# A row of expert probabilities, spread to all partitions: expert first in place of token first

### What does this kernel compute?

```python
h = _L0_tok_ref(x, L0_tok_w, L0_tok_b)                       # top 525 of 750 tokens
h = h + _L0_attn_ref(_layernorm(h), Wq, Wk, Wv, Wo, proj)    # linear attention
h = h + _L0_ffn_ref(_layernorm(h), w_router, ...)

# in _L0_ffn_ref, E = 4, cap = 262
probs = jax.nn.softmax(jnp.einsum('bnc,ec->bne', x, w_router), axis=-1)
gate, idx = jax.lax.top_k(jnp.swapaxes(probs, 1, 2), cap)
# the chosen tokens go through w1, softmax attention (12 heads of 16) and gelu, then w2,
# each expert with its own number of channels; the outputs are weighed with gate
```

### What does the change do?

The row lies in memory as 4 experts x 525 tokens in place of 525 tokens x 4 experts. The probabilities get a tile of their own, `prob`, with the experts ahead of the tokens of a partition; the store to DRAM writes one piece of 5 floats for each expert and partition, the spread itself is the same, and each comparison reads 525 neighbouring floats in place of every fourth.

```diff
-        prow = fk_nd[0:TP, 0:K * E].rearrange("p (k e) -> p k e", e=E)
+        prow = fk_nd[0:TP, 0:K * E].rearrange("p (e k) -> p e k", e=E)
...
-        pr = sb("pr", [TP, 3, TT, E])
+        pr = sb("pr", [TP, 2, TT, E])
+        prob = sb("prob", [TP, E, TT])
...
-                        sp.dma_start(prob_row.rearrange("a (p t) -> (a p) t", t=TT * E),
-                                     pr[:, 2, :, :].rearrange("p t e -> p (t e)")).then_inc(q["prob_out"], 16)
+                        sp.dma_start(prob_row.rearrange("a (e p t) -> p (a e) t", e=E, t=TT),
+                                     prob[:, :, :]).then_inc(q["prob_out"], 16)
...
-                        dve.tensor_tensor(pr[:, 2, :, :], pr[:, 0, :, :],
+                        dve.tensor_tensor(prob[:, :, :].rearrange("p e t -> p t e"), pr[:, 0, :, :],
                                           lg_s[:, 2, :].unsqueeze(2).to_broadcast([TP, TT, E]),
                                           ALU.mult).then_inc(q["prob"], 1)
...
-                                go(dve.scalar_tensor_tensor(out=place().bitcast(BF16)[:, 0:K], in0=prow[:, :, e],
-                                                            scalar=pr[:, 2, t, e:e + 1], in1=tie[:, t, :],
+                                go(dve.scalar_tensor_tensor(out=place().bitcast(BF16)[:, 0:K], in0=prow[:, e, :],
+                                                            scalar=prob[:, e, t:t + 1], in1=tie[:, t, :],
                                                             op0=ALU.subtract, op1=ALU.is_gt,
                                                             accum_out=rank2[:, t, e:e + 1]))
...
-                        link(dve.tensor_tensor(gate[:, :, :], chosen[:, :, :],
-                                               pr[:, 2, :, :].rearrange("p t e -> p e t"), ALU.mult))
+                        link(dve.tensor_tensor(gate[:, :, :], chosen[:, :, :], prob[:, :, :], ALU.mult))
```

### What did one profiled run look like?

The page is one execution under the profiler, slowest core; times in us unless marked ns, Lnnn a source line. Parts: engine busy times, 40 slices in busy tenths (PEclk is TensorE's granted clock), DMA queues, the critical chain, the costliest instruction groups (busy, mean ns, idle before and its releaser), DMA issues. The chain is left out here.

```text
span 2015.4 us, 25766 instructions
## 1 busy us (share of the span) xinstructions
PE 1413.1 (70%) x9552; PEld 960.6 (48%) x9552; DVE 1048.1 (52%) x3123; ACT 603.2 (30%) x1497; POOL 424.6 (21%) x283
## 2 busy tenths in 40 slices
PE   0005636798768876897859877897769876883697
PEld 0004425555545554655635556555545654553445
DVE  3742083555635662656536663566355563666181
ACT  0001203153314512253314512351315431450244
POOL 4751322211203121301203120401212120310000
PEclk9996557589676977598756977598758966697779
DMA  3615009000640019001730027001910065000500
GB/s 118 162 57 82 9 27 151 11 2 27 102 76 3 28 35 144 2 8 37 113 50 2 27 58 121 2 10 36 141 22 1 27 95 82 3 9 19 81 1 10
DMA packets 84339, 100.32 MB, mean 50 GB/s; under 512 B 12561, under 2 KB 77693, under 8 KB 83366
## 3 DMA queue, kind: packets, MB, share of 16 engines
q1 hardware_dynamic: 78298, 89.16, 25.5%
q0 software_dynamic: 4608, 4.66, 0.8%
q10 hardware_dynamic: 1300, 4.70, 0.6%
HBM read 70.21 MB, written 27.32 MB: 48 GB/s over the span
## 5 line engine op out<-in xcount | busy, mean ns | idle before, releaser
L1273 DVE TENSOR_REDUCE mxh<-ps 105x1 f32<-105x263 f32 x960 | 357.4, 423 | 348.8 <-PE ps L769 343.1
L769 PE MATMUL ps<-sk,sa 112*105 112x263 bf16 x960 | 296.8, 391 | 131.8 <-DMA sk<-part_d 106.6
L984 ACT ACTIVATE pT<-ps 105x263 f32<-105x263 f32 x960 | 306.5, 397 | 195.2 <-PE ps L794 193.0
L769 PEld LDWEIGHTS ps<-sk,sa 112*105 112x105 bf16 x960 | 135.7, 161 | 275.9 <-issue 147.8
L794 PE MATMUL ps<-sa,sk 115*105 115x263 bf16 x960 | 231.0, 316 | 12.4 <-ACT pT L984 6.8
L621 PE MATMUL ps<-yT_nd,w_s 96*128 96x263 f32 (+3 forms) x640 | 205.7, 487 | 19.7 <-ACT gT_w L885 14.9
L1238 DVE SCALAR_TENSOR_TENSOR unread<-fk_nd,pr,tie 105x525 bf16<-105x525 f32 x160 | 180.3, 1194 | 18.8 <-issue 17.4
L611 PE MATMUL ps<-ident,xn 105*96 105x105 f32 x160 | 27.0, 329 | 210.5 <-PEq L1317 177.1
L621 PEld LDWEIGHTS ps<-yT_nd,w_s 96*128 96x128 f32 (+3 forms) x640 | 143.1, 231 | 64.3 <-issue 21.1
L794 PEld LDWEIGHTS ps<-sa,sk 115*105 115x105 bf16 x960 | 124.1, 137 | 89.1 <-ACT pT L984 77.8
L808 PE MATMUL ps<-pT,va 105*32 105x263 f32 x1920 | 141.2, 414 | 5.2 <-ACT pT L984 5.2
(11 more groups left out here) (155 smaller groups left out, 1816.9 us busy)
## 6 DMA issues: line engine op xcount, KB each, us to landing
pq<-part_d SPq DMA_DIRECT2D x56, 197.2 KB, 6.6
pk<-part_d SPq DMA_DIRECT2D x56, 197.2 KB, 8.5
sa<-part_d SPq DMA_DIRECT2D x56, 197.2 KB, 6.5
sk<-part_d SPq DMA_DIRECT2D x56, 197.2 KB, 7.7
part_d<-work SPq DMA_DIRECT2D x48, 197.2 KB, 6.2
fk_nd<-prob_row SPq DMA_DIRECT2D x8, 861.3 KB, 5.2
part_d<-gT_w SPq DMA_DIRECT2D x24, 197.2 KB, 5.9
part_d<-pT SPq DMA_DIRECT2D x24, 197.2 KB, 8.6
```

The costliest lines, as they stand in the source:

```text
L769: pe.matmul(ps[0:TP, a_bank["s1", item], 0:n], sa[0:SK, h, cols(t)], sk[0:SK, h, W2C * half:W2C * half + n], start=True, stop=True).then_i ...
L984: act.activation(pT[:, n % 2, i % GH, W2C * half:W2C * (half + 1)], ps[0:TP, a_bank["s2", 2 * i + half], 0:W2C], ACT.Exp, scale=DH ** -0.5 ...
L1273: dve.tensor_reduce(mxh[:, h, t, half:half + 1], ps[0:TP, a_bank["s1", item], 0:W2C - half], AX.X, ALU.max).then_inc(q["s1_free"], 1)
```

### How long did it take before?

| what | before |
|---|---|
| time, median of 3 runs | 2015.78 us (2013.12 to 2024.49) |
| span of the profiled execution | 2015.4 us |
| TensorE matmul busy | 1413.1 us (70%) |
| VectorE (DVE) busy | 1048.1 us (52%) |
| ScalarE (ACT) busy | 603.2 us (30%) |
| GpSimd (POOL) busy | 424.6 us (21%) |
| mean DMA rate | 50 GB/s |

### What was expected?

The prediction took DVE's 20 comparisons at the head of each round to hold back everything up to attention; about 7 us sooner in each of eight rounds, 56 us in all, gave 1959 us, range 1938 to 1985.

### Faster or slower?

Faster: a run takes 3.2% less time than it did.

The changed kernel takes 1957.02 us in the median of four runs (1940.24 to 1970.87), against 2014.45 us for the kernel before (2007.49 to 2024.49). The ratio is 0.9675 with a 95% interval of 0.9601 to 0.9749. The profiled execution has a span of 1945.8 us, near the lower end of its runs, where that of before had 2015.4 us; the two profiles are therefore 69.6 us apart, more than the medians (57.4 us). The ratio counts only runs in the faster state and leaves out the run of 1970.87 us, so that it is lower than the quotient of the two medians.

A forecast was written before the change was run, and what follows sets the result against it.

The forecast's parts named there:

- What one comparison saves: DVE's 20 comparisons opening each round: about 0.37 us saved each, somewhat more if neighbours overlap, 7.4 to 8.6 us a round.
- What reaches the end: From the first comparison to attention's start on TensorE: front moves forward about 7 us in each of eight rounds, 56 us.
- The subtractions between: Line 1131's subtractions, queued behind fifteen comparisons in seven rounds: the first can start about 6 us sooner, ScalarE's half being ready.
- The strongest way to the other side: Transfers between 969 and 1027 us, limited by their own traffic and other waits, keep attention's start; time about 2018 us.
- The store in smaller pieces: Probabilities stored in 420 pieces of 20 bytes, not 105 of 80: a microsecond or two where exposed, before the first comparisons.

### Why was the prediction right?

The main cause of the gain is that each comparison reads its 525 probabilities from neighbouring floats and no longer from floats 16 bytes apart: its median duration fell from 1147 to 760 ns, and 20 of them stand at the head of each of eight rounds. From the first comparison to the masked input the eight rounds took 249.1 us in sum before and take 188.4 now. With the reading alone changed the kernel took 1951.94 us; with everything but the reading changed it took 2006.15 us, beside 2011.86 us for the kernel before. With comparisons that read every second float, 8 bytes apart, they took 761 ns and the kernel 1958.03 us.

A rival that those times alone would leave is the TensorE clock, whose mean granted share was 0.763 in the profile before and 0.782 after. It can't account for most of the gain: two executions close in clock, 2003.33 us at 0.771 before and 1966.5 at 0.772 changed, are still 37 us apart, and the stretch from the first comparison to the masked input, which is 60.7 us shorter in sum, took the same 249.1 us with the old reading at 0.63 and at 0.66. Whether the change has a part in the higher clock of the whole is open.

The forecast was 1959 us and the measured time 1957.02. Step by step:

- **What one comparison saves.** The forecast took the speed of another instruction of the same kind, which compares 750 neighbouring floats in 995 ns, scaled it to 697 ns for 525, and subtracted that from the 1.07 us between two starts: 0.37 us at least. Two starts are now 0.69 us apart (fifteen lie between 1133.74 and 1144.04 us), so 0.385 us are saved. The like operation in the same profile was the right guide, but the closeness of the figure is partly luck, because two slips cancelled. The comparison takes 760 ns and not 697: rows of 131, 525 and 750 elements took 349, 760 and 995 ns, which lie on a straight line of about 1.04 ns an element with about 0.21 us besides (an estimate from these three), so that time does not shrink in proportion to length. And a whole duration was subtracted from a distance between starts, though neighbours overlap by about 0.08 us. Duration against duration (1147 and 760 ns) gives the same saving, 0.387 us.
- **What reaches the end.** The forecast moved the whole front of a round, from the comparisons to the start of attention, by about 7 us in each of eight rounds, 56 us in all. In the profiles the masked input is ready 7.4 to 7.7 us sooner in each round, and attention starts sooner by 60.1 us in sum over the rounds, 7.5 us in the mean (by 1.0 to 12.6 in single rounds, since the transfers between vary). For the last round the forecast read 20.18 us of comparisons with nothing beside them. That row left out the first comparison, which made 23.1 us in all, and GpSimd did run beside that one: its addition began 0.05 us earlier, and the comparison took 3.02 us in place of 1.15. Neither slip touched the sum, which took 7 us for this round as for the others; it was 7.4.
- **The subtractions between.** The forecast had the first one start about 6 us sooner, because ScalarE's part was ready by then. It starts 5.7 us sooner (10.3 us into the round in place of 16.0), and ScalarE is ready at 8.3 to 8.8 in the four rounds whose first comparison is not held up. In the round of the profile after, the square that it waits for ends 8.3 us behind the first comparison (1133.74):

```profile
1141.47 0.60 ACT L916 ACTIVATE pT<-ps 96x526 f32<-96x526 f32 x1
```

  This was a near thing: with comparisons over 131 tokens only, DVE waits there for ScalarE, up to 4.45 us in the round looked at, and of 66 us less DVE work 31.8 us arrived at the masked input (39.8 us by the medians of the times).
- **The strongest way to the other side** was that the transfers ahead of attention, limited by their own traffic, would hold attention where it was. Its premise agrees with the trace, its conclusion does not: from the masked input to attention the DMA engines are full (a share of 1.01 and 1.03 in one round before and after), and that stretch keeps its length, 345.4 us in sum over the rounds before and 346.0 after. But its start hangs on the comparisons, so a full stretch moved forward unshortened.
- **The store in smaller pieces** was put at a microsecond or two where it is exposed, from no row. Its landing took 1.9 us in place of 1.4 (median of eight, before and after):

```profile
prob_row<-pr SPq DMA_DIRECT2D x8, 8.2 KB, 1.4
prob_row<-prob SPq DMA_DIRECT2D x8, 8.2 KB, 1.9
```

  The first comparisons, ahead of which it stands exposed, started at 281.01 us before and at 280.54 after, and with everything but the reading changed the ratio to before was 0.999 (0.9949 to 1.0031): no cost is seen in the times.

What the forecast did not see is how much of an execution's time changes by itself: what remains of the span behind the fronts spread from 1123 to 1143 us over six kernels, without regard to the change. The granted clock goes with it. Of thirteen further executions of the kernel before, the longest, 2023.35 us, had a mean granted TensorE clock of 0.760, and the shortest, 1994.1 us, one of 0.776; those between follow nearly in order. Two single executions of one kernel can thus lie half the gain of this change apart, and a stretch whose length does not go with the clock tells more than the span.

### What carries over to other kernels?

Look in the same profile for a like instruction on neighbouring data: its time tells what a stepped reading costs, if the part that does not shrink with the length is allowed for and durations are set against durations; at 16 bytes between floats the step cost 0.387 us of 1.147 here. A full DMA stretch doesn't swallow a gain ahead of it if its start waits for that gain; ask what issues its first transfer, not how busy it is. Then ask which other engine ends next: the same saving a second time would have given only part of itself, because in four of the rounds ScalarE's square ends only 1.5 to 2 us before the point that DVE has now reached.

### What did the runs show of the hardware?

**Steps.** In these comparisons DVE reads single floats at the same speed with a step of 4 or 8 bytes (760 and 761 ns for 525), and much slower with 16 (1147 ns); no step between 8 and 16 was run. The Trainium skill, page "SBUF — State Buffer", section "Door 1: The DMA port swizzle", tells of 16-byte lines, of which two or more accesses have to fall in each line for full speed. By that rule the step of two floats is free and the step of four is not, and these runs agree. The same paragraph also gives "4 fp32" as how far one can stride for free; read as a step of four floats, that is the step that took 1147 ns here, and the measurement decides against it.

**VectorE and GpSimd.** Two engines that share no data held each other up. In the kernel after, this is GpSimd's view of one round's subtractions, the first beside DVE's comparisons, the second beside none:

```profile
1145.49 3.02 POOL L1020 TENSOR_TENSOR work<-work 96x526 bf16<-96x526 f32 x1 [12.34 <-ACT work L919]
1148.85 1.18 POOL L1020 TENSOR_TENSOR work<-work 96x526 bf16<-96x526 f32 x1 [0.33 <-ACT work L919]
```

The first takes 3.02 us for the work that takes 1.18, and 4.52 us at the same place in the kernel before, whose comparisons run longer. In both it ends 1.0 us behind the last of the four comparisons in a row there (1148.51 behind 1147.48, and 972.72 behind 971.73), as if it had done little until they were over. With comparisons over 131 tokens, at 0.35 us each, the same subtraction takes 1.38 us. (GpSimd's spans in a trace are rough.) The other way round, DVE's multiplication of 20 elements waits beside GpSimd's last subtraction:

```profile
1153.65 1.19 POOL L1020 TENSOR_TENSOR work<-work 96x526 bf16<-96x526 f32 x1 [1.22 <-ACT work L919]
1153.83 1.05 DVE L1246 TENSOR_TENSOR gate<-chosen,prob 105x20 f32<-105x20 f32 x1
```

It ends at 1154.88 us, just behind GpSimd's 1154.84, after 1.05 us. In the kernel before the neighbouring selection (line 1243) took 0.98 us at this point, and takes 0.18 now: the hold has passed from one instruction to the next, so the selection's fall from 884 to 180 ns in the mean is no part of the gain. It passes on once more with comparisons over 131 tokens: there the multiplication takes 0.18 us, and the addition behind it 1.16 in place of 0.16.

GpSimd also holds the first comparison in four rounds. In the kernel after, the first of these two fences is from the first round, where GpSimd's addition starts 0.06 us ahead of the comparison, and the second from the third round, where the addition is over before it:

```profile
280.48 2.21 POOL L1050 TENSOR_TENSOR base_b<-tok,u 105x960 f32<-105x960 f32 x1 [4.97 <-POOLq L1317]
280.54 2.72 DVE L1239 SCALAR_TENSOR_TENSOR unread<-fk_nd,prob,tie 105x525 bf16<-105x525 f32 x1
```

```profile
707.93 2.20 POOL L1050 TENSOR_TENSOR base_b<-tok,u 105x960 f32<-105x960 f32 x1 [16.89 <-issue]
710.60 0.77 DVE L1239 SCALAR_TENSOR_TENSOR unread<-fk_nd,prob,tie 105x525 bf16<-105x525 f32 x1
```

The comparison takes 2.7 us in the four rounds in which the addition starts with it (the first, second, seventh and last) and 0.77 in the other four. The Trainium skill, page "GPSIMD Engine Reference", section "1. Specifications", says that GpSimd's SBUF interfaces are shared with VectorE and contended by VectorE instructions in a 2-port performance mode or with two SBUF inputs. The comparisons, the multiplication and the addition have two SBUF inputs, and the traces agree. The selection that was held in the kernel before has one; whether it ran in such a mode no run here shows, and none took GpSimd's work away altogether.
